# A decoder layer on eight cores: VectorE's reciprocal in place of Ln, Exp and a Newton step, and the query bias summed on VectorE in place of twelve matmuls

### What does this kernel compute?

```python
# 1: time-mixed attention, 1024 hidden channels (x mixed with its neighbour in time)
R, K, V = (mix_m(xn) @ Wm.T + bm for m in "rkv")
e  = exp(clip(-relu(time_decay) * t_rem + K, -20, 10))
eu = exp(clip(U + K, -20, 10))
WKV = (shift(cumsum(e * V)) + eu * V) / (shift(cumsum(e)) + eu)
x = x + (sigmoid(R) * WKV) @ Wo.T + bo
# 2: cross-attention to the context, scores of 256 x 256 for a sequence
Q, K, V = xn @ Wq.T + bq, ctx @ Wk.T + bk, ctx @ Wv.T + bv
x = x + softmax((Q @ K.T + side) / sqrt(32)) @ V @ Wo.T + bo
# 3: feed-forward with a gate
x = x + sigmoid(xr @ W_r.T) * (relu(xk @ W_k.T) ** 2 @ W_v.T)
```

### What does the change do?

The quotient of the chunks and the gate's 1/(1+exp) lose Ln and Exp on ScalarE and the Newton step on VectorE; VectorE's reciprocal is used. The bias group and its operands `bq_hi`, `bq_lo` are gone: VectorE sums bias times key over the four blocks of 128 channels, two instructions in each of chunks 1 to 4, the sum is split in two parts, and two matmuls with ones sum over partitions ahead of chunk 6's projections; `bias_side` moves into chunk 6 on VectorE. The banks of the chunks' projections are dealt out anew, with other waits. The remainders of `g` 1 to 3 move into chunk 0, some constants and weight splits move, the load of `wvx_raw` comes later, the quotient stands ahead of the clip of `ee`, and the last store is cut at column 256 and not 384.

```diff
-LAST_PARTS = (slice(0, 384), slice(384, C))
+LAST_PARTS = (slice(0, C // 2), slice(C // 2, C))
...
+        def attn_bank(m, c):
+
+            if c == 0:
+                return acc[1 + "kvr".index(m)]
+            if m == "r":
+                return bank[2]
+            return bank[(0, 1, 3)[(2 * (c - 1) + "kv".index(m)) % 3]]
...
             def query_bias():
 
-                pe.wait_ge(bq_rest, 1)
-                pe.wait_ge(key_rest, KC)
-                bank_left(pe, BQ_GROUP - 4)
-                for k in range(KC):
-                    last = three(ring_bank(BQ_GROUP)[:, :], (bq_hi[:, k, :], bq_lo[:, k, :]),
-                                 whole(key_hi, key_lo, k), k == 0, k == KC - 1)
-                last.then_inc(bq_proj, 1)
+                pe.wait_ge(ks_rest, 1)
+                pe.wait_ge(r_exp, HC - 2)
+                te.matmul(bank[2][:, :], ones[:, :], ks_hi[:, :], start=True, stop=False)
+                te.matmul(bank[2][:, :], ones[:, :], ks_lo[:, :], start=False, stop=True).then_inc(bq_proj, 1)
...
-            query_bias()
             for c in range(HC):
+                if c == HC - 2:
+                    query_bias()
                 for m in "kvr":
                     project(m, c)
...
-                if c > 0:
-                    reciprocal(c - 1)
...
-            def gate_reciprocal(s):
+            def gate_exponent(s):
                 act.wait_ge(capped, s + 1)
                 sc.activation(gate[:, s, :], gate[:, s, :], ACT.Exp, scale=-1.0).then_inc(gate_exp, 1)
-                act.wait_ge(gate_exp, 3 * s + 1)
-                sc.activation(grec[:, s, :], gate[:, s, :], ACT.Ln, bias=1.0).then_inc(gate_exp, 1)
-                act.wait_ge(gate_exp, 3 * s + 2)
-                sc.activation(grec[:, s, :], grec[:, s, :], ACT.Exp, scale=-1.0).then_inc(gate_exp, 1)
...
+            def key_sum_step(j):
+
+                for n, part in enumerate((key_hi, key_lo)):
+                    term, col = rounded(part[:, j, :]), xcols[:, 0, j:j + 1]
+                    if j == 0 and n == 0:
+                        ve.tensor_scalar(key_sum[:, :], term, col, None, ALU.mult).then_inc(ks_sum, 1)
+                    else:
+                        dve.wait_ge(ks_sum, 2 * j + n)
+                        ve.scalar_tensor_tensor(out=key_sum[:, :], in0=term, scalar=col, in1=key_sum[:, :],
+                                                op0=ALU.mult, op1=ALU.add).then_inc(ks_sum, 1)
...
             def quotient(c):
-                dve.wait_ge(rc_done, 2 * c + 2)
+                dve.wait_ge(d_done, 2 * c + 2)
                 dve.wait_ge(sv_scan, 2 * c + 2)
-                ve.scalar_tensor_tensor(out=sv[:, :, 0:T], in0=sv[:, :, 0:T], scalar=MIX["v"], in1=rc[:, :, :],
-                                        op0=ALU.mult, op1=ALU.mult).then_inc(y_done, 1)
-                ve.tensor_tensor(rc[:, :, :], rc[:, :, :], ss[c % 2][:, :, 0:T], ALU.mult).then_inc(y_done, 1)
-
-            def refine(c):
-
-                dve.wait_ge(y_done, 3 * c + 2)
+                d = ss[c % 2][:, :, 0:T]
+                ve.reciprocal(d, d).then_inc(rc_done, 1)
+                dve.wait_ge(rc_done, c + 1)
                 if c > 0:
                     dve.wait_ge(y_rest, c)
-                ve.scalar_tensor_tensor(out=yy[:, :, :], in0=rc[:, :, :], scalar=2.0, in1=sv[:, :, 0:T],
-                                        op0=ALU.subtract, op1=ALU.mult).then_inc(y_done, 1)
+                ve.scalar_tensor_tensor(out=yy[:, :, :], in0=sv[:, :, 0:T], scalar=-MIX["v"], in1=d,
+                                        op0=ALU.mult, op1=ALU.mult).then_inc(y_done, 1)
 
             def chunk(c):
                 decayed(c)
                 ve.tensor_scalar(eu[:, :, :], eu[:, :, :], CLIP_LO, CLIP_HI, ALU.max, ALU.min).then_inc(eu_clip, 1)
+                if c == HC - 2:
+                    bias_side()
+                if c > 0:
+                    quotient(c - 1)
                 dve.wait_ge(e_exp, c + 1)
...
-                if c > 0:
-                    quotient(c - 1)
-                    refine(c - 1)
+                if c == 0:
+                    g_remainder(1)
...
+                if c == 0:
+                    g_remainder(2)
+                    g_remainder(3)
...
+                    if 1 <= c <= KC:
+                        key_sum_step(c - 1)
+                    elif c == HC - 3:
+                        key_sum_rest()
...
-            def gate_refine(s):
-                dve.wait_ge(gate_exp, 3 * s + 3)
-                ve.scalar_tensor_tensor(out=gate[:, s, :], in0=gate[:, s, :], scalar=1.0, in1=grec[:, s, :],
-                                        op0=ALU.add, op1=ALU.mult).then_inc(newton, 1)
-                dve.wait_ge(newton, 2 * s + 1)
-                ve.scalar_tensor_tensor(out=grec[:, s, :], in0=gate[:, s, :], scalar=-2.0, in1=grec[:, s, :],
-                                        op0=ALU.add, op1=ALU.mult).then_inc(newton, 1)
+            def gate_reciprocal(s):
+                dve.wait_ge(gate_exp, s + 1)
+                ve.tensor_scalar(gate[:, s, :], gate[:, s, :], 1.0, None, ALU.add).then_inc(gate_sum, 1)
+                dve.wait_ge(gate_sum, s + 1)
+                ve.reciprocal(grec[:, s, :], gate[:, s, :]).then_inc(gate_ready, 1)
```

More of the change, by code:

```diff
@@ L119, in decoder @@
         act_hi, act_lo = split_pair("act", 17, (P, BT, KC, T))
-        spare = [0]
+        spare = [4 * N]
         def temp(name, shape, dt=F32):
@@ L130, in temp @@
             return sb(name, shape, dt)
-        eu, euv, er, rc, yy = (temp(n, [P, BT, T]) for n in ("eu", "euv", "er", "rc", "yy"))
+        eu, euv, er, yy = (temp(n, [P, BT, T]) for n in ("eu", "euv", "er", "yy"))
         y_hi, y_lo = ([temp(f"y_{h}{j}", [P, N], F32R) for j in range(2)] for h in ("hi", "lo"))
@@ L137, in decoder @@
         bias_row = sb("bias_row", [P, C])
+        key_sum, ks_lo = slot("key_sum", 4, (P, N)), slot("ks_lo", 4, (P, N), F32R)
+        ks_hi = sb("ks_hi", [P, N], F32R)
         mask = sb("mask", [P, BT * (T + 1)])
@@ L145, in decoder @@
         nbr, buk, negw, bvm = (sb(n, [P, HC]) for n in ("nbr", "buk", "negw", "bvm"))
-        shift, eps, half = sb("shift", [P, 1]), sb("eps", [P, SUB]), sb("half", [P, SUB])
+        eps, half = sb("eps", [P, SUB]), sb("half", [P, SUB])
         stats, mv, rstd = sb("stats", [P, SUB, 6]), sb("mv", [P, SUB, 2]), sb("rstd", [P, SUB])
@@ L173, in decoder @@
             sem(n) for n in ("key_proj", "key_high", "key_rest", "g_proj", "g_high", "g_rest"))
-        bq_high, bq_rest, bq_proj, fs_biased = (
-            sem(n) for n in ("bq_high", "bq_rest", "bq_proj", "fs_biased"))
+        ks_sum, ks_high, ks_rest, bq_proj, fs_biased = (
+            sem(n) for n in ("ks_sum", "ks_high", "ks_rest", "bq_proj", "fs_biased"))
         x_biased = sem("x_biased")
@@ L217, in decoder @@
             sem(n) for n in ("fk_proj", "fr_proj", "fv_proj", "relu_done", "squared", "act_high", "act_rest"))
-        capped, gate_exp, newton, gated, res3 = (
-            sem(n) for n in ("capped", "gate_exp", "newton", "gated", "res3"))
+        capped, gate_exp, gate_sum, gate_ready, gated, res3 = (
+            sem(n) for n in ("capped", "gate_exp", "gate_sum", "gate_ready", "gated", "res3"))
         FIRST_ATTN = 2 * KC
@@ L229, in decoder @@
         PARTS = (
-            (("o", 0), ("o", 1), ("kvr", 3, 0), ("kvr", 3, 1), ("kvr", 3, 2)),
+            (("kvr", 2, 2), ("o", 0), ("o", 1), ("kvr", 3, 0), ("kvr", 3, 1), ("kvr", 3, 2)),
             (("kvr", 4, 0), ("kvr", 4, 1), ("kvr", 4, 2), ("o", 2)),
@@ L240, in ring_bank, with attn_left @@
         def ring_bank(n):
-            return bank[n % 4]
-        def attn_group(m, c):
-            return BQ_GROUP + 1 + 3 * c + "kvr".index(m)
+            return bank[n % 4] if n < FIRST_ATTN else bank[(n + 2) % 4]
+        def attn_bank(m, c):
[4 more added lines that the diff above has]
+            return bank[(0, 1, 3)[(2 * (c - 1) + "kv".index(m)) % 3]]
+        def attn_left(pe, m, c):
+            if c == 0:
+                pe.wait_ge(mix_done, 3 * KC)
+            elif m == "r":
+                if c == 1:
+                    pe.wait_ge(g_rest, 3)
+                else:
+                    pe.wait_ge(r_exp, c)
+                if c == HC - 2:
+                    pe.wait_ge(fs_biased, BT)
+            elif m == "v":
+                if c == 1:
+                    pe.wait_ge(g_rest, 2)
+                else:
+                    pe.wait_ge(arg_done, c)
+            elif c == 1:
+                pe.wait_ge(g_rest, 1)
+            elif c == 2:
+                pe.wait_ge(g_rest, 4)
+            else:
+                pe.wait_ge(ev_done, c - 1)
         def bank_left(pe, n):
@@ L251, in bank_left @@
                 pe.wait_ge(g_rest, n - KC + 1)
-            elif n == BQ_GROUP:
-                pe.wait_ge(fs_biased, BT)
             elif n < FIRST_VAL:
[L255 to L259, removed]
+                if n == FIRST_VAL - 4:
```

(111 more changed lines are left out.)

28 lines of the change are left out of this document (4 added, 24 removed).

### What does the profiler show before the change?

How to read it: one execution, slowest core, us unless ns; L and a number is a source line. 1 busy time by engine, 2 the same in 40 slices (tenths; PEclk the granted TensorE clock), 3 DMA queues, 4 the chain that set the end, 5 groups by cost and what they waited for, 6 DMA issues and landing times.

```text
span 221.7 us, 2798 instructions; the slowest of 8 cores (218.2 to 221.7 us)
## 1 busy us (share of the span) xinstructions
PE 213.3 (96%) x934; PEld 178.4 (80%) x934; DVE 170.1 (77%) x278; ACT 133.8 (60%) x242; POOL 79.6 (36%) x87
## 2 busy tenths in 40 slices
PE   8797997999999999999999999999999999999995
PEld 6585785888888888888888888889879889879884
DVE  0568999987989896969879498395837588486966
ACT  2427999678786674746867555116996533349450
POOL 1005999131235254260903040032833207414500
PEclk9999998888888888888888888888888888999999
DMA  6999996399778976619977308950449473000103
GB/s 146 228 259 360 323 324 121 85 185 211 155 184 207 300 211 135 120 38 255 186 124 148 108 0 114 282 222 0 189 77 207 95 127 67 0 0 3 47 0 142
DMA packets 8365, 33.16 MB, mean 150 GB/s; under 512 B 928, under 2 KB 1312, under 8 KB 7072
## 3 DMA queue, kind: packets, MB, share of 16 engines
q0 software_dynamic: 2880, 12.85, 32.5%
q1 hardware_dynamic: 5472, 20.15, 28.6%
HBM read 31.95 MB, written 1.05 MB: 149 GB/s over the span
## 4 chain that ended last, share of the span: by engine, by line
PE 71%; DVE 12%; ACT 6%; DMA 6%; issue 2%; POOL 1%; SPq 1%; POOLq 0%; ACTq 0%
PE bank L376 22%; PE bank L378 22%; PE bank L377 22%; DMA x_sb<-in_x 6%; PE bank L441 1%; DVE grec L1259 1%; DVE stats L1011 1%; PE bank L443 1%; PE bank L450 1%; PE bank L544 1%; DVE grec L1252 1%; DVE fmix_k L1222 1%; ACT fwr_lo L708 1%; ACT fwr_hi L843 1%; DVE x_sb L1262 1%
## 5 line engine op out<-in xcount | busy, mean ns | idle before, releaser
L1393 POOL TENSOR_TENSOR y_lo<-yy,y_hi 128x512 fp32r<-128x512 f32 x7 | 9.0, 1287 | 49.3 <-ACT y_hi L685 49.3
L708 ACT ACTIVATE ring_lo<-ring_raw 128x512 fp32r<-128x512 f32 (+1 forms) x27 | 17.5, 648 | 0.0
L1416 POOL TENSOR_TENSOR rstd<-mv,eps 128x1 f32<-128x1 f32 (+1 forms) x10 | 2.8, 283 | 38.2 <-DVE mv L1016 37.6
L376 PE MATMUL bank<-mix_k_hi,ring_hi 128*128 128x512 f32 x32 | 13.9, 435 | 1.6 <-issue 1.6
L1429 POOL TENSOR_TENSOR x_sb<-x_sb,bias_row 128x512 f32<-128x512 f32 x8 | 14.1, 1769 | 1.1 <-DVE xn L1021 1.1
L378 PE MATMUL bank<-ring_hi,y_lo 128*128 128x512 f32 x32 | 13.9, 433 | 0.0
L376 PE MATMUL bank<-mix_v_hi,ring_hi 128*128 128x512 f32 x32 | 13.9, 433 | 0.0
L377 PE MATMUL bank<-mix_r_lo,ring_hi 128*128 128x512 f32 x32 | 13.9, 433 | 0.0
L378 PE MATMUL bank<-mix_k_hi,ring_lo 128*128 128x512 f32 x32 | 13.9, 433 | 0.0
L376 PE MATMUL bank<-ring_hi,y_hi 128*128 128x512 f32 x32 | 13.8, 433 | 0.0
L377 PE MATMUL bank<-mix_v_lo,ring_hi 128*128 128x512 f32 x32 | 13.8, 433 | 0.0
(11 more groups left out here) (216 smaller groups left out, 702.6 us busy)
## 6 DMA issues: line engine op xcount, KB each, us to landing
ring_raw<-in_w_kvr SPq DMA_DIRECT2D x8, 768.0 KB, 11.1
ring_lo<-in_w_kvr POOLq DMA_DIRECT2D x7, 768.0 KB, 8.0
cw_raw<-in_ctx_wk SPq DMA_DIRECT2D x4, 512.0 KB, 7.9
ring_raw<-in_wo_t SPq DMA_DIRECT2D x8, 256.0 KB, 4.7
ring_lo<-in_wo_t POOLq DMA_DIRECT2D x8, 256.0 KB, 6.2
x_sb<-in_x SPq DMA_DIRECT2D x2, 512.0 KB, 12.9
wqx_raw<-in_xwq SPq DMA_DIRECT2D x2, 512.0 KB, 14.8
wvx_raw<-in_xwv_t SPq DMA_DIRECT2D x1, 1024.0 KB, 9.5
```

The costliest lines, as they stand in the source:

```text
L376: te.matmul(dst, ah, bh, start=first, stop=False)
L708: sc.activation(dst, src, ACT.Copy, scale=-1.0).then_inc(done, 1)
L1393: gp.tensor_tensor(dst, src, rounded(hi), ALU.subtract).then_inc(done, 1)
```

### How long did it take before?

| | |
|---|---|
| time, median of 2 runs (lowest to highest) | 224.14 us (224.07 to 224.22) |
| the profiled execution's own time | 224.23 us |
| its span on the slowest core (all cores) | 221.7 us (218.2 to 221.7) |
| PE busy | 213.3 us, 96%, 934 matmuls |
| VectorE (DVE) busy | 170.1 us, 77%, 278 instructions |
| ScalarE (ACT) busy | 133.8 us, 60% |
| GpSimd (POOL) busy | 79.6 us, 36% |
| chain that ended last | PE 71%, DVE 12%, ACT 6%, DMA 6% |
| mean granted TensorE clock, slowest core | 0.865 |

### What happened to the run time?

Run time went up by 9.1%.

The changed kernel took 243.74 us (median of 11 runs, 243.04 to 245.28) against 224.01 us before in the same comparison (10 runs): a ratio of 1.091, with a 95% interval of 1.086 to 1.095, so 9% slower. The profiled execution took 244.32 us, with a span of 242.5 us on its slowest core.

A forecast was written before the change was run, and what follows sets the result against it. The prediction took TensorE to bound the chunks, with VectorE falling behind after the change. It summed 224.1 - 2.6 (start) + 5 (chunks) + 5.5 (gates' end) = 232 us, with 221 to 242 in 8 of 10 cases.

The forecast's parts named there:

- The price of the reciprocal: Chunks and gates on VectorE: a wide reciprocal of 512 elements estimated at 3.5 us, against 0.69 for a plain instruction.
- the direction: Whole kernel: slower by over 2% given 0.67, within 2% 0.27, faster by over 2% 0.06.
- the rival: Chunks and gates: reciprocal costs 0.7 us like a plain instruction, only the matmuls count, 221.5 us; no separate chance given.
- The gates' end: Gates: four times 3.5 + 0.43 = 15.7 us replace 6.5, 3.6 us of waits go, some 5.5 us added.
- The start: Before the chunks: ten matmuls fewer on TensorE are worth 2.6 us, where VectorE also loses work.
- 5 us for the chunks up to the last Wo products: Chunks: VectorE falls behind through reciprocals, key sum and moved remainders of `g`; 5 us charged before the last Wo products.
- 7 times 2.1 and 5.6 us: VectorE's extra work: net 2.1 us more in a chunk from the reciprocal, 5.6 us over four chunks from the key sum.
- The 1.4 us of waits for `eu`: Chunks: the part of VectorE's slack seen as waits for `eu`, 1.4 us a chunk, said to be gone after the change.

The follow-up runs named there:

- run 32: Not a follow-up run or kernel: words of the sentence "In the two traces these two additions run 32 times", a count of VectorE's additions.

### Why was the prediction wrong?

**The outcome's cause.** The change made VectorE the bound of a kernel that TensorE had bounded. The main cause is the wide reciprocal: it takes 3.35 us for 128 x 512, and with the product behind it replaces three instructions of 0.69 us. With the twelve matmuls of the bias group put back, and the reciprocals and the rest of the change left in, the kernel took 233.2 us against 221.3, so 11.9 over, where the whole change costs 19.7 (20.1 by its ratio on that chip). The second cause is the key sum, and mostly the place of its two matmuls. With Ln and Exp back and the key sum kept the kernel took 229.6 us, 8.3 over; TensorE stood still for 10.7 us ahead of chunk 6, and VectorE for 6.5 us after it. Moved behind all chunks, the same two matmuls left 2.8 us of it, on another chip. Some 3 of the 10.7 us come from a load that waits for the key sum and holds back the weights that ScalarE needs; no run moved this load alone. Both of these kernels hold the rest of the change too (banks, moved remainders, the store). As the two losses add up to 20.2 us against 20.1 for the whole, that rest costs next to nothing, if the costs add.

**The price of the reciprocal, and the direction.** The forecast took 3.5 us, from 158 ns for a reciprocal of two elements and so 7 ns an element. It was 3.35, and from 512 and 256 elements (3.348 and 1.747 us) it is 6.25 ns an element over a fixed 0.15. That it came so close is in part luck: the same working with the fixed part left in gives 3.7 us, and with the median of the two small reciprocals, 162 ns, 9 ns an element and 4.8 us. The direction was right, and the rival, a reciprocal at 0.7 us and a time of 221.5, fell.

**The gates' end.** It was forecast 5.5 us longer and was 6.2 longer. The addition ahead of each gate's reciprocal took 0.70 us and not 0.43, and the reciprocal less than forecast. With a plain instruction in the reciprocals' place this stretch went back from 30.9 us to 24.2, before the change 24.7.

**The start.** 2.6 us were to be won from ten fewer matmuls. The first chunk starts 3.3 us earlier. Not all of it is owed to the matmuls: with them back it still started 1.7 us earlier than before, on another chip. VectorE was also rid of three remainders of `g` ahead of the chunks and of the bias's low part (1.51 us); no run takes these apart, and cores of one execution differ by some 2 us here.

**The step that failed: 5 us for the chunks up to the last Wo products.** This stretch grew by 20.6 us. The forecast had the extra work nearly right: 7 times 2.1 and 5.6 us, so VectorE at 12.3 us a chunk, and with the key sum's 1.4 at 13.7; measured were 12.67 and 14.1 between the starts of two chunks. Then it charged 5 us for all of it, without a working, as though the slack of the chunks would take up the rest. Two things were wrong in that. First, there was no slack to take it up. One window of TensorE's steady pace of 12.6 us stood for all eight chunks, but the first three chunks of the kernel before start 9.35, 10.25 and 11.26 us apart, and a VectorE that needs 12.66 loses 5.5 us there; this is nearly all of the 6.0 us by which the reciprocals lengthen the chunks with the bias group put back. (The 1.4 us of waits for `eu` are 8.3 us over six waits, so 1.0 over eight chunks.) At 12.67 VectorE is full, and each further instruction lies on the path: 14.1 with the key sum, while with Ln and Exp back the same key sum leaves the fourth and fifth chunk 12.39 us apart, no more than before the change. Second, the forecast counted the key sum by its instructions and never looked at where TensorE, which takes its instructions in order, has to stand still for them. The remainder of the sum is the last instruction of chunk 5 on VectorE, the matmuls for it are ahead of chunk 6's projections on TensorE, and in between lies the lead that TensorE has over VectorE. The stop uses up this lead and then starves VectorE for a round trip of 6 us: two matmuls, a projection, an exponential. The two chunks on either side of it start 20.39 us apart.

**What was left out on the other side.** The middle became 2.9 us shorter. The clock rose from 0.81 to nearly full at about 190 us in both spans, and 14 us more of the later kernel's middle lay behind that; at 0.19 of the clock they are worth some 2.7 us, an estimate.

The Trainium skill, "VectorE: DVE Perf Modes", section "First, the fixed hardware budget", says that the reciprocal is an iterative divide with a repeat count of 8. The trace agrees that an element costs several times a plain one, at 6.25 ns against 1.05 (693 and 424 ns for 512 and 256 elements), a factor of 6. The Trainium skill, "TensorE: Matmul & The Clock Gate", section "What's actually happening", says that a clock gate gives TensorE 2.4 or 1.2 GHz by how busy it has been of late. Here, behind the stop of 15.9 us, the matmuls started 0.43 us apart, and after seven of them 0.26 apart again, which agrees in kind for the lower level; the slow matmuls cost about 1.2 us. The 0.26 us are a granted clock of 0.81, which is neither of the two.

### What carries over to other kernels?

Before work is moved to an engine with slack, divide its busy time by chunk and add the new work, and set this beside the pace of each chunk, the first ones too: at 100% the next instruction costs its full length, whatever average the page shows. Where one engine's result is needed by another that takes its work in order, count the place as well as the work: a consumer that runs ahead waits out its whole lead, and the producer may starve after that. Put such a consumer where its operand is long ready, and look at whose buffers and queues the longer life of the inputs holds back.

### What did the runs show of the hardware that was not expected?

The cost of the reciprocal is linear in its elements. With 0.15 us fixed and 6.25 ns an element, from the 3348 ns of 512 elements and the 1747 ns of 256 in this line, two elements make 158 ns, and they took 158 to 166.

```profile
L1110 DVE RECIPROCAL ss<-ss 128x256 f32<-128x256 f32 x2 | 3.5, 1747 | 0.0
```

The cost of a plain VectorE addition in the chunks depends on what GpSimd does beside it. `ss` plus `eu`, 0.69 us before, took 1.32 us on the mean after the change and GpSimd's remainder of `yy` went from 1.29 to 1.84 us, in the groups' means, while `sv` plus `euv` fell from 1.11 to 0.79 us. The mean mixes two durations, 0.69 and 1.53 us:

```profile
L1092 DVE TENSOR_TENSOR ss<-ss,eu 128x512 f32<-128x512 f32 x8 | 10.5, 1315 | 0.7
...
83.56 1.92 POOL L1395 TENSOR_TENSOR y_lo<-yy,y_hi 128x512 fp32r<-128x512 f32 x1 [9.66 <-ACT y_hi L710]
84.50 1.53 DVE L1092 TENSOR_TENSOR ss<-ss,eu 128x512 f32<-128x512 f32 x1
...
114.07 0.69 DVE L1092 TENSOR_TENSOR ss<-ss,eu 128x512 f32<-128x512 f32 x1
```

In the two traces these two additions run 32 times. The eleven that took 1.50 to 1.53 us all overlap one of GpSimd's additions or subtractions (of `y_lo` or of `x_sb`), and none of the 21 that took 0.68 to 0.70 us does. So the two hinder each other when they run at the same time, and the change moved the meeting to another place of the chunk. No run took one of them away.
